# Attention scores on two row halves of the array, constant rows by transfer, and larger score units

## Chip, cores and metric

One Trainium2 chip, one of its cores. The metric is device time in microseconds for one launch; the median of three runs is told below. TensorE is called PE, VectorE DVE, ScalarE ACT, GpSimd POOL, and SP issues transfers (DMA).

## The reference

The input x is (2, 512, 128). Attention has 16 heads of 8 dimensions, with one extra key and value per batch made from `cond`, a causal mask, and an additive mask whose parts are given. Then come two layers of routed experts, each with a residual; the first takes the attention's output.

```python
k = concat([k_img, k_word]); v = concat([v_img, v_word])      # per head, 8 dims
scores = einsum('bhqd,bhkd->bhqk', q, k) / sqrt(8)
scores = where(kj <= qi + 1, scores, -10000) + mask
out = softmax(scores) @ v ; out = out @ c_proj_w + c_proj_b
x = x + experts_of_512_hidden(out, top 2 of 8)
x = x + experts_with_capacity(modulated(x), top 2 of 8)
```

## The kernel before, in words

**Rows of scores.** The scores are wanted in nearly full precision from bf16 products. Each of q and k is split into three bf16 parts, and six products of parts are stacked along the contraction: `ROWS` = 48 rows of a 128-row tile hold them (`Q_PART`, `K_PART`). Rows 64 to 66 of the key tile `kr` hold the mask's three parts against ones in the query tile `qr`; rows 96 to 98 of `qr` hold three parts of minus the row's maximum against ones in `kr`. The other rows are zero. ACT fills both tiles with these constants at the start (L752 to L760), ahead of two copies that PE waits for (`wqk`, `rows_own` L763). The parts of q and k are made by ACT and DVE, stored by SP to two DRAM tensors per batch (`store_parts` L481) and loaded as rows per group of four heads (`load_rows` L511); four slots serve eight groups, so groups 4 to 7 load the mask row and zeros again and wait for the slot (L514).

**Two passes.** For each group n (two batches x four groups) PE makes *first scores*, queries down (`score` L983): for each of four query tiles t and each pair of heads, a product of (t+1) x 128 columns and a mask product (identity times causal triangle, L995) into one of two pairs of PSUM banks. DVE reduces a pair of banks to maxima (L1485), combines them with the image key's scores and splits them in three (`maxima` L1428). PE transposes these (`maxT` L1053), DVE copies them (L1496), and SP writes them into rows of `qr` (`store_max` L524).

Then come *second scores*, keys down (`second_scores` L998): one image unit (k = 0, four column tiles, L1006) and eleven units per group, by chunk of 128 keys: four units of 512 columns (key chunk 0), four of 384, two of 2 x 256, one of 4 x 128, each head followed by its mask product L1016. They go to three banks in turn. ACT takes the exponential of each unit (L809, L816). PE multiplies by the values (`values` L1020) into bank 7 in column tiles of 32, one chunk after the other, ahead of them the image values (L1027). The sums are copied from bank 7 by ACT for groups 0 to 4 (`O_BY_ACT`, L798) and by DVE for 5 to 7 (L1475).

**Order.** The order is written out by `a_pieces`, `b_pieces` and `merged` (L336 to L377): iteration n holds the eight first-score pieces and a maxT of group n, merged with the second scores and values of group n - 2. Iterations 8 and 9 hold, in place of first scores, transposes and projection of batch 0 (`on`, `onT`, `aT`, `route`, `a`, `count`); batch 1's follow alone. All engines follow the same list. Piece i on the two bank pairs waits for DVE's release of piece i - 2 (L1048); a unit v waits for the exponential of unit v - 3:

```python
                v = s_index(n, k)
                to = bank(4 + v % 3)
                if v >= 3:
                    pe.wait_ge(exp_done, v - 2)
```

Between the pieces ACT and DVE split the experts' weights into a high and a low part: `high_part` L786 on ACT and `low_part` L1415 on DVE at unit numbers `high_at`, `low_at` (L442), fifteen within attention, about two per group, then three in the tail of batch 1. POOL loads the weights (L666) once the second group's rows have landed (L673), and clears two tensors.

**Queues.** SP: inputs, `store_parts(0)`, mask rows, rows of groups 0 and 1, `store_parts(1)`, rows of 2 and 3, then maxima and later rows (L531 to L546). POOL makes identity, triangles and index tables at the start, then the mask's parts (L657 to L660). After attention come routing, dispatch through DRAM and the experts.

## Time and profile before

| | |
|---|---|
| runs | 380.7, 380.99, 382.12 us; median 380.99 |
| profiled execution, first to last instruction (span) | 379.8 us; its own time beyond the span is not listed, the median of the runs lies 1.2 us above the span |
| busy share of the span | PE 76%, its weight loads 51%, DVE 69%, ACT 49%, POOL 33% |
| mean granted clock of PE | 0.886 |
| steps in time | preparation to 34.8 us, attention to 145, tail and routing to 165, first experts to 280, second experts to the end |

A shared line belongs to all instructions that a helper records. A timeline row gives the start and the length of an instruction or of a run of equal ones; matmuls are pipelined, so starts tell more than lengths. Idle time stands in brackets with what ended it.

### The profile page before, as it was taken

How to read it: one execution, taken by the hardware profiler on the slowest of the kernel's cores; microseconds unless marked ns; L12 is line 12 of the kernel's file. 1: busy time of each engine (PE TensorE's matmuls, PEld its weight loads, DVE VectorE, ACT ScalarE, POOL GpSimd, SP SyncE). 2: the span in 40 equal slices, each digit the busy share in tenths (PEclk: the TensorE clock that was granted, in tenths of full speed). 3: DMA queues.
4: the chain of work that ended last, by engine and by line, in shares of the span. 5: the costliest groups of instructions: out<-in, count | busy, mean ns of one | idle time of the engine just before them, and what ended most of it. 6: DMA issues, size and time to landing. Idle time of an engine off the chain costs nothing.

```text
span 379.8 us, 8168 instructions
## 1 busy us (share of the span) xinstructions
PE 289.4 (76%) x2765; PEld 194.1 (51%) x2765; DVE 262.9 (69%) x702; ACT 186.8 (49%) x413; POOL 124.9 (33%) x161
## 2 busy tenths in 40 slices
PE   2747669999998985579699999999916375599800
PEld 1346334444454543269698666666506343288700
DVE  4386867778887677779976777777675686278503
ACT  7333045678765773247645444445392216157502
POOL 8404000011101116771653322222220278037760
PEclk9975899999999998579999999999975669599975
DMA  5669990555331323542686111110002011412114
GB/s 162 260 186 268 310 378 19 148 156 160 102 112 59 114 65 98 163 167 80 212 232 190 42 31 30 30 29 16 23 26 99 14 49 43 104 44 61 43 39 166
DMA packets 23238, 43.07 MB, mean 113 GB/s; under 512 B 4173, under 2 KB 13612, under 8 KB 23070
## 3 DMA queue, kind: packets, MB, share of 16 engines
q0 software_dynamic: 8336, 26.47, 21.0%
q1 hardware_dynamic: 13758, 13.38, 13.4%
q10 hardware_dynamic: 1104, 2.70, 1.8%
q8 instruction: 24, 0.39, 0.4%
q14 instruction: 16, 0.13, 0.1%
HBM read 26.99 MB, written 15.30 MB: 111 GB/s over the span
## 4 chain that ended last, share of the span: by engine, by line
PE 50%; DVE 15%; POOL 11%; DMA 10%; issue 6%; ACT 5%; SPq 1%; ACTq 1%; POOLq 0%; DVEq 0%
PE pair L1164 10%; POOL y_rows L741 6%; PE bank L1013 5%; PE bank L1035 5%; PE pair L993 5%; DMA y_rows<-y_sb,id_lead 4%; POOL x_slots L687 4%; PE bank L1185 3%; PE pair L1134 3%; DVE mA L1485 2%; PE bank L1027 2%; PE bank L1174 2%; PE bank L1016 2%; PE pair L995 2%; DMA back<-y_rows 2%
## 5 line engine op out<-in xcount | busy, mean ns | idle before, releaser
L1485 DVE TENSOR_REDUCE mA<-pair 128x2 f32<-128x256 f32 (+3 forms) x64 | 50.9, 819 | 19.1 <-PE pair L995 18.9
L670 POOL DMA_DIRECT2D w_ring<-in_L_ffn_W_dram x24 | 18.4, 769 | 121.5 <-DVE w_sb L1425 102.7
L816 ACT ACTIVATE p_ring<-bank 128x512 f32<-128x512 f32 (+1 forms) x88 | 45.5, 578 | 21.2 <-PE bank L1016 21.2
L835 ACT ACTIVATE h<-pair,cols 128x128 f32<-128x128 f32 x108 | 30.7, 375 | 42.3 <-PE pair L1134 32.9
L687 POOL DMA_INDIRECT x_slots<-sent,slot x32 | 35.4, 1108 | 33.5 <-DVE slot L1739 19.2
L1164 PE MATMUL pair<-w_sb,h 128*128 x180 | 41.3, 379 | 0.0
L725 POOL DMA_INDIRECT y_rows<-y_sb,id_now x19 | 21.4, 1124 | 56.9 <-DVE y_sb L1633 40.2
L993 PE MATMUL pair<-kr,qr 128*128 128x128 bf16 (+3 forms) x128 | 33.4, 319 | 4.3 <-DVE mA L1485 3.3
L1013 PE MATMUL bank<-qr,kr 128*128 128x512 bf16 (+3 forms) x128 | 33.1, 302 | 0.5
L1425 DVE SCALAR_TENSOR_TENSOR w_sb<-w_ring,w_sb 128x1024 f16<-128x1024 f32 x24 | 29.2, 1216 | 0.2 <-ACT w_sb L789 0.2
L835 ACT ACTIVATE h<-bank,cols 128x128 f32<-128x128 f32 x76 | 21.7, 368 | 13.6 <-PE bank L1174 6.4
L995 PE MATMUL pair<-causal_a,identb 128*128 128x128 bf16 x128 | 26.7, 229 | 0.0
L1164 PEld LDWEIGHTS pair<-w_sb,h 128*128 128x128 f16 x180 | 17.6, 98 | 17.8
L993 PEld LDWEIGHTS pair<-kr,qr 128*128 128x128 bf16 x128 | 12.8, 102 | 26.9 <-issue 12.8
L789 ACT ACTIVATE w_sb<-w_ring 128x1024 f16<-128x1024 f32 x24 | 25.8, 1079 | 0.9 <-PE bank L1035 0.5
L1016 PE MATMUL bank<-causal_b,identb 128*128 128x128 bf16 x128 | 24.5, 219 | 0.0
L1035 PE MATMUL bank<-p_ring,v_sb 128*9 128x512 f32 (+3 forms) x256 | 23.2, 435 | 0.1
L1185 PE MATMUL bank<-w_sb,h 128*128 (+1 forms) x276 | 19.8, 219 | 3.1 <-DVE h L1622 2.9
L1134 PE MATMUL pair<-xgT,w_sb 128*128 128x128 f16 x276 | 19.5, 219 | 1.9 <-issue 1.5
L1290 PE MATMUL bank<-w_sb,hT 128*128 128x128 f16 (+1 forms) x288 | 19.2, 225 | 2.0 <-DVE hT L1790 2.0
L1134 PEld LDWEIGHTS pair<-xgT,w_sb 128*128 (+1 forms) x276 | 17.0, 98 | 5.4 <-issue 2.2
L1290 PEld LDWEIGHTS bank<-w_sb,hT 128*128 128x128 f16 (+1 forms) x288 | 17.7, 105 | 3.9 <-DVE hT L1790 2.5
(300 smaller groups left out, 615.8 us busy)
## 6 DMA issues: line engine op xcount, KB each, us to landing
w_ring<-in_L_ffn_W_dram POOLq DMA_DIRECT2D x24, 512.0 KB, 5.0
x_slots<-w_sb POOLq DMA_DIRECT2D x2, 2064.0 KB, 20.1
fc_sb<-in_L_ffn_c_fc_dram POOLq DMA_DIRECT2D x4, 512.0 KB, 5.9
cp_sb<-in_L_ffn_c_proj_dram POOLq DMA_DIRECT2D x4, 512.0 KB, 7.1
back<-y_rows SPq DMA_DIRECT2D x8, 256.0 KB, 3.2
kr<-k_rows SPq DMA_DIRECT2D x8, 204.0 KB
qr<-q_rows SPq DMA_DIRECT2D x8, 192.0 KB
x_slots<-w_sb ACTq DMA_DIRECT2D x1, 1290.0 KB, 6.7
```

Source lines behind the costliest of these rows:

```text
L687: pool.indirect_dma_start(dst, bass.IndirectOffsetOnAxis(ap=slots[:, k, b, r:r + 1], axis=0), row.bitcast(F16) if dst is x0_d else row, No ...
L816: act.activation(p_ring[:, w % P_RING, 0:width], bank(4 + v % 3)[:, 0:width], ACT.Exp).then_inc(exp_done, 1)
L835: ins = act.activation(to[:, c * P:(c + 1) * P], got[:, c * P:(c + 1) * P], ACT.Gelu, bias=cols[:, bass.ds(e * HC + (bias_row + c), 1)], s ...
L993: mm(to[:, 0:n_keys], qr[:, n % SLOTS, j, t * P:(t + 1) * P], kr[:, n % SLOTS, j, IMG:IMG + n_keys], start=True, stop=False)
L995: ins = mm(to[:, t * P:n_keys], identb[:, :], causal_a[:, :], start=False, stop=True)
L1013: mm(to[:, i * width:(i + 1) * width], kr[:, n % SLOTS, j0 + i, IMG + kc * P:IMG + (kc + 1) * P], qr[:, n % SLOTS, j0 + i, kc * P:], start ...
L1016: ins = mm(to[:, i * width:i * width + P], identb[:, :], causal_b[:, :], start=False, stop=True, skip_group_check=True)
L1035: ins = mm(bank(7)[32 * j:32 * j + HD + 1, kc * P:], v_sb[:, b, kc, g * G + j, :], p_ring[:, w % P_RING, i * width:(i + 1) * width], start ...
L1134: ins = mm(bank(1 + s)[:, m * P:(m + 1) * P], w1_all[wq][:, bass.ds(e * HID + m * P, P)], xgT[:, s, xq, :], start=(n == 0), stop=(n == len ...
L1164: ins = mm(bank(3), h1[:, s, hq, k * P:(k + 1) * P], w2_all[wq][:, bass.ds(e * (HC * HID) + k * HID, HID)], start=(k == 0 and n == 0), sto ...
L1290: ins = mm(bank(4 + e % 2)[0:k, t * P:t * P + D], hT[:, e % 2, hq, c, t * P:t * P + k], cp16[wq][:, e, c * D:(c + 1) * D], start=(c == 0 a ...
L1485: dve.tensor_reduce(mA[:, b, t, g * G + 2 * hp:g * G + 2 * hp + 2], got[:, :, 0:(t + 1) * P], AX_X, ALU.max).then_inc(a_used, 1)
```

## The change

Two heads of a pair now stand in rows 0 to 63 and 64 to 127 of `qr` and `kr`: 48 rows of parts, 3 of mask, 3 of maxima, 10 zero each. Scores and masks are products on 64 rows, each with its half of the array, into two banks. As a half holds only half of the identity, each half's mask takes two products (identity and a swapped identity, with triangles to match). The image columns become 64, so that both halves' image keys stand side by side. Eight slots, one per group, hold all constants from the start. The eleven units become ten of 512 columns, made and waited for in pairs; three chunks of values instead of four. The mask goes through DRAM; constants come by eight transfers on ACT's queue from a row that DVE makes; ACT copies all outputs.

```diff
+HALF = P // 2
+MASK_ROW = ROWS
+MAX_ROW = ROWS + 3
+END_ROW = ROWS + 6
+SLOTS = B * NG
+IMG = 64
+KEY_AT = (0, IMG // 2)
+KR_W = IMG // 2 + IMG + S
...
+    for segments in (((0, 0),), ((0, 1),), ((1, 0), (3, 0)), ((1, 1), (3, 1)), ((2, 0), (2, 1))):
+        out += [(half, segments) for half in range(2)]
...
+CHUNKS = (((0,), 0, 4), ((1, 3), 4, 8), ((2,), 8, 10))
-O_BY_ACT = 5
+O_BY_ACT = 8
...
+                    out[n] += [("s", n, k) for k in ([0] if kc == 0 else []) + chunk_units(kc)[::2]]
...
-        high_at = [8 + 6 * n for n in range(in_units)]
-        low_at = [v + 3 for v in high_at]
+        high_at = [3 + 3 * n for n in range(in_units)]
+        low_at = [v + 1 for v in high_at]
...
+                for half in range(2):
+                    rows = slice(HALF * half, HALF * half + ROWS)
+                    first = KEY_AT[half]
+                    heads = slice(g * G + half, (g + 1) * G, 2)
+                    sp.dma_start(qr[rows, n], q_rows_d[b][:, heads, :]).then_inc(qk_in[n], 16)
+                    sp.dma_start(kr[rows, n, :, first:first + IMG + S], k_rows_d[b][:, heads, :]
+                                 ).then_inc(qk_in[n], 16)
...
-                for m in range(3):
-                    sp.dma_start(qr[MAX_ROW + m:MAX_ROW + m + 1, n % SLOTS], mrow[m * G:(m + 1) * G, n % 2, :]
-                                 ).then_inc(max_in[n % SLOTS], 16)
+                for half in range(2):
+                    rows = slice(HALF * half + MAX_ROW, HALF * half + END_ROW)
+                    sp.dma_start(qr[rows, n], mrow[32 * half:32 * half + 3 * G // 2, n % 2, :]
+                                 ).then_inc(max_in[n], 16)
+            sp.wait_ge(mask_ready, 1)
+            sp.dma_start(mask_d.rearrange("b m t -> b (m t)"), mpart[:, :, :].rearrange("b m t -> b (m t)")
+                         ).then_inc(mask_out, 16)
             store_parts(0)
-            sp.wait_ge(filled, 2)
-            sp.wait_ge(trimmed, 1)
-            sp.wait_ge(mask_ready, 1)
-            load_mask(0, 0, SLOTS, masked)
+            sp.wait_ge(cleared, 1)
+            sp.wait_ge(mask_out, 16)
+            load_mask(0)
             rows_stored(0)
...
+            load_mask(1)
             rows_stored(1)
             for n in range(groups):
                 store_max(n)
-                if 0 < n and n + SLOTS - 1 < groups:
-                    load_rows(n + SLOTS - 1)
+                if n < NG:
+                    load_rows(n + NG)
...
-            step(pool.memset(fill[:, :], 0.0))
-            step(pool.memset(fill[MASK_ROW:MASK_ROW + 3, 1:2], ONES2))
-            pool.memset(fill[MAX_ROW:MAX_ROW + 3, 2:3], ONES2).then_inc(fill_ready, 1)
-            pool.memset(zero_row[:, :], 0.0)
+                         (onesb, 1.0), (hmask, 1.0), (swap, 0.0), (causal_as, 0.0), (causal_bs, 0.0)):
+            for t in (HALF, -HALF):
+                last = pool.affine_select(out=swap[:, :], in_=swap[:, :], compare_op=ALU.not_equal, fill=1.0,
+                                          base=t, pattern=[[-1, P]], channel_multiplier=1)
+            for half in range(2):
...
+                pool.affine_select(out=causal_as[rows, :], in_=causal_as[rows, :], compare_op=ALU.is_ge, fill=MASKED,
+                                   base=first, pattern=[[-1, P]], channel_multiplier=1)
+                step(pool.affine_select(out=causal_bs[rows, :], in_=causal_bs[rows, :], compare_op=ALU.is_ge,
+                                        fill=MASKED, base=-first, pattern=[[1, P]], channel_multiplier=-1))
...
-            act.wait_ge(fill_ready, 1)
-            for t, col in ((qr, 1), (kr, 2)):
...
+            act.wait_ge(row_ready, 1)
+            act.wait_ge(zeroed, 1)
+            act.wait_ge(cleared, 1)
+            for half in range(2):
+                row, first = HALF * half, KEY_AT[half]
+                act.dma_start(qr[row + MASK_ROW:row + MAX_ROW].rearrange(whole),
+                              in_row[:, :, IMG:].broadcast_to([3, wide, S])).then_inc(filled, 16)
+                act.dma_start(kr[row + MAX_ROW:row + END_ROW, :, :, first:first + IMG + S].rearrange(whole),
+                              in_row.broadcast_to([3, wide, IMG + S])).then_inc(filled, 16)
+                for t, first_row in ((qr, MAX_ROW), (kr, END_ROW)):
...
+                    act.dma_start(to.rearrange(whole),
+                                  zeros[0:HALF - first_row, 0:S].bitcast(BF16).rearrange("p (o t) -> p o t", o=1)
+                                  .broadcast_to([HALF - first_row, wide, S])).then_inc(filled, 16)
+            act.wait_ge(wqkv_in, 16)
+            act.copy(wqk[:, :, :].rearrange("p i (d h) -> p i d h", h=H),
...
+                for i in range(2):
+                    act.wait_ge(s_done, v + i + 1)
+                    w = p_index(n, k + i)
+                    if w >= P_RING:
+                        act.wait_ge(pv_done, chunk_of(w - P_RING) + 1)
+                    act.activation(p_ring[:, w % P_RING, :], bank(4 + (v + i) % 3), ACT.Exp
+                                   ).then_inc(exp_done, 1)
...
+                for part_no in range(3):
+                    for half in range(2):
+                        rows = slice(HALF * half, HALF * (half + 1))
+                        to = a_bank(("score", n, t, hp))[:, half, :]
+                        if part_no == 0:
+                            first = KEY_AT[half] + IMG
+                            mm(to[:, 0:n_keys], qr[rows, n, hp, t * P:(t + 1) * P],
+                               kr[rows, n, hp, first:first + n_keys], start=True, stop=False,
+                               tile_position=(HALF * half, 0))
+                            continue
+                        own = half == part_no - 1
+                        ins = mm(to[:, t * P:n_keys], (identb if own else swap)[rows, :],
+                                 (causal_a if own else causal_as)[rows, :], start=False, stop=(part_no == 2),
+                                 tile_position=(HALF * half, 0))
...
+                    for jj in range(G // 2):
+                        ins = mm(to[HALF * jj:HALF * (jj + 1), :], kr[:, n, jj, 0:IMG], qr[:, n, jj, :],
+                                 start=True, stop=True, tile_position=(0, HALF * jj))
...
+                if v >= 2:
+                    pe.wait_ge(exp_done, v - 1)
...
+                            to = bank(4 + (v + half) % 3)
...
+            dve.memset(key_row[:, :], 1.0)
+            dve.memset(kr[:, :, :, 0:KR_W - S].rearrange("p s j t -> p (s j) t"), 0.0).then_inc(cleared, 1)
             dve.memset(zeros[:, :], 0.0).then_inc(zeroed, 1)
+            dve.wait_ge(zeroed, 1)
+            dve.memset(key_row[:, 1:IMG], 0.0).then_inc(row_ready, 1)
```

The second scores' products follow the same form as the first ones': per segment a score and two masks, each for both halves, then one signal per half.

## Rows read from the trace of the kernel before

**Rows 1.** Table by stages: length; busy PE, PEld, DVE, ACT, POOL; clock, DMA.
```profile
103.02:114.59 11.57, 11.50 (x107) 5.31 (x107) 9.24 (x17) 8.24 (x16) 1.45 (x3) 1.00 0.36 113
```

**Rows 2.** PE's timeline, steady period: start, length, line, operation, shapes, count.
```profile
91.29 1.08 PE L1027 MATMUL bank<-pimg,vimg_bd 128*128 128x512 f32 x2
...
93.28 0.34 PE L993 MATMUL pair<-kr,qr 128*128 128x384 bf16 x1
93.45 0.22 PE L995 MATMUL pair<-causal_a,identb 128*128 128x128 bf16 x1
93.50 0.33 PE L993 MATMUL pair<-kr,qr 128*128 128x384 bf16 x1
...
96.73 0.22 PE L1016 MATMUL bank<-causal_b,identb 128*128 128x128 bf16 x1
96.88 0.62 PE L1035 MATMUL bank<-p_ring,v_sb 128*9 128x256 f32 x8
97.43 0.23 PE L993 MATMUL pair<-kr,qr 128*128 128x128 bf16 x1
...
97.61 0.22 PE L995 MATMUL pair<-causal_a,identb 128*128 128x128 bf16 x1
97.76 0.40 PE L1007 MATMUL bank<-qr,kr 128*32 128x512 bf16 x4
98.09 0.39 PE L1013 MATMUL bank<-qr,kr 128*128 128x512 bf16 x1
```

**Rows 3.** Timeline of PE's weight loads, the same period.
```profile
97.43 0.10 PEld L993 LDWEIGHTS pair<-kr,qr 128*128 128x128 bf16 x1 [0.43 <-issue]
97.44 0.10 PEld L995 LDWEIGHTS pair<-causal_a,identb 128*128 128x128 bf16 x1
```

**Rows 4.** DVE's timeline, a steady period: reduction and low weight part.
```profile
96.54 1.23 DVE L1485 TENSOR_REDUCE mA<-pair 128x2 f32<-128x1024 f32 x1 [0.52 <-PE pair L995]
97.68 1.22 DVE L1425 SCALAR_TENSOR_TENSOR w_sb<-w_ring,w_sb 128x1024 f16<-128x1024 f32 x1
```

**Rows 5.** ACT's timeline, a steady period: high weight part and exponentials.
```profile
99.18 1.06 ACT L789 ACTIVATE w_sb<-w_ring 128x1024 f16<-128x1024 f32 x1
100.13 1.57 ACT L816 ACTIVATE p_ring<-bank 128x512 f32<-128x512 f32 x3
```

**Rows 6.** ACT's timeline, start of the kernel (ACTq is its queue of transfers).
```profile
6.83 0.60 ACTq L771 DMA_DIRECT2D x_slots<-w_sb  x1
...
7.78 3.92 ACT L755 ACTIVATE kr<-fill 128x4352 f32<-128x4352 f32 x1
11.72 0.41 ACT L763 COPY rows_own<-rows_sb 3x128 f32<-3x128 f32 x1
15.69 0.62 ACT L779 CAST part<-q 128x512 bf16<-128x512 f32 x1 [3.55 <-DVE q L1335]
```

**Rows 7.** POOL's timeline, start of the kernel.
```profile
11.97 1.14 POOL L660 TENSOR_TENSOR mpart<-mres,mpart 2x512 bf16<-2x512 f32 x1
...
32.45 3.13 POOL L670 DMA_DIRECT2D w_ring<-in_L_ffn_W_dram  x4 [18.77 <-DMA kr<-k_rows]
```

**Rows 8.** The chain that ended last, in order of time.
```profile
47.59 4.80 DMA qr<-mrow
```

**Rows 9.** PE's timeline: first score, first full iteration, the last iterations.
```profile
34.82 0.26 PE L993 MATMUL pair<-kr,qr 128*128 128x128 bf16 x1 [0.67 <-issue]
...
59.69 0.38 PE L993 MATMUL pair<-kr,qr 128*128 128x512 bf16 x1
...
117.19 0.38 PE L993 MATMUL pair<-kr,qr 128*128 128x512 bf16 x1
...
121.84 0.33 PE L1057 MATMUL pair<-identb,mp 128*12 128x128 bf16 x3 [1.21 <-DVE mp L1447]
...
142.93 1.16 PE L1035 MATMUL bank<-p_ring,v_sb 128*9 128x256 f32 x16
```

**Rows 10.** ACT's timeline after the last values.
```profile
144.16 3.02 ACT L789 ACTIVATE w_sb<-w_ring 128x1024 f16<-128x1024 f32 x3 [0.53 <-PE bank L1035]
```

More of the change, by code:

```diff
@@ L82, in score_units @@
     out = []
-    for kc in range(KC):
-        heads = 1 if kc < 2 else kc if kc == 2 else 4
-        out += [(kc, heads, j) for j in range(0, G, heads)]
+    for segments in (((0, 0),), ((0, 1),), ((1, 0), (3, 0)), ((1, 1), (3, 1)), ((2, 0), (2, 1))):
+        out += [(half, segments) for half in range(2)]
     return out
@@ L294, in build @@
         max_in = [sem(f"max_in{n}") for n in range(SLOTS)]
+        masked = [sem(f"masked{b}") for b in range(B)]
         sent0, tx_done, xgT_ready, mm1_done, gelu1_done, h1_ready, mm2_done, gelu2_done, h2_ready, \
@@ L406, in chunk_of, with s_piece @@
             n, k = divmod(w, NU)
-            return n * KC + UNITS[k][0]
+            return n * NCH + [c for c in range(NCH) if k < CHUNKS[c][2]][0]
+        def s_piece(n, k):
+            return n * (NU // 2 + 1) + (k + 1) // 2
         def table(eng, row, first, n):
@@ L449, in lows_before @@
             at = schedule.index(piece)
-            return sum(1 for p in schedule[:at] if p[0] == "s" and s_index(*p[1:]) in low_at)
+            return sum(1 for p in schedule[:at] if p[0] == "s" and s_piece(*p[1:]) in low_at)
         block = ctx.enter_context(nc.Block())
@@ L1000, in second_scores @@
                 v = s_index(n, k)
-                to = bank(4 + v % 3)
-                if v >= 3:
-                    pe.wait_ge(exp_done, v - 2)
                 if k == 0:
-                    pe.wait_ge(max_in[n % SLOTS], 48 * (n // SLOTS + 1))
-                    for j in range(G):
-                        ins = mm(to[32 * j:32 * (j + 1), :], kr[:, n % SLOTS, j, 0:IMG], qr[:, n % SLOTS, j, :],
-                                 start=True, stop=True, tile_position=(0, 32 * j))
-                    return ins
@@ L1010, in second_scores @@
-                kc, heads, j0 = UNITS[k - 1]
-                width = S - kc * P
-                for i in range(heads):
-                    mm(to[:, i * width:(i + 1) * width],
-                       kr[:, n % SLOTS, j0 + i, IMG + kc * P:IMG + (kc + 1) * P], qr[:, n % SLOTS, j0 + i, kc * P:],
-                       start=True, stop=False, skip_group_check=True)
-                    ins = mm(to[:, i * width:i * width + P], identb[:, :], causal_b[:, :],
-                             start=False, stop=True, skip_group_check=True)
@@ new lines, in second_scores @@
+                    return
+                if v >= 2:
+                    pe.wait_ge(exp_done, v - 1)
+                segments = UNITS[k - 1][1]
+                for no, (kc, jj) in enumerate(segments):
+                    width = S - kc * P
+                    at_col = 0 if no == 0 else S - width
+                    for part_no in range(3):
+                        for half in range(2):
+                            rows = slice(HALF * half, HALF * (half + 1))
+                            to = bank(4 + (v + half) % 3)
+                            if part_no == 0:
+                                first = KEY_AT[half] + IMG + kc * P
+                                mm(to[:, at_col:at_col + width], kr[rows, n, jj, first:first + P],
+                                   qr[rows, n, jj, kc * P:], start=True, stop=False,
+                                   tile_position=(HALF * half, 0), skip_group_check=True)
+                                continue
+                            own = half == part_no - 1
+                            ins = mm(to[:, at_col:at_col + P], (identb if own else swap)[rows, :],
+                                     (causal_b if own else causal_bs)[rows, :], start=False,
+                                     stop=(part_no == 2), tile_position=(HALF * half, 0), skip_group_check=True)
+                            if part_no == 2 and no == len(segments) - 1:
+                                ins.then_inc(s_done, 1)
@@ L1022, in values @@
+            def values(n, c):
                 b, g = divmod(n, NG)
[L1023 to L1024 removed]
+                pe.wait_ge(exp_done, s_index(n, chunk_units(c)[-1]) + 1)
+                if c == 0:
                     if n:
@@ L1056, in _ @@
                     for t in range(KC):
-                        ins = tr(to[0:3 * G, t * P:(t + 1) * P], mp[:, t, :, :].rearrange("p m h -> p (m h)"),
-                                 identb[:, :])
+                        for half in range(2):
+                            ins = tr(to[32 * half:32 * (half + 1), t * P:(t + 1) * P], mp_pad[:, t, half::2], identb[:, :],
+                                     tile_position=(0, 32 * half))
                 elif kind == "on":
```

167 lines of the change are left out of this document (76 added, 91 removed).

## The prediction, made before the change was run

> **What bounds the kernel now.** I read the table by stages first, to find where TensorE (PE) is full, then the timelines of the engines over one period of that stage, then the start and the end of attention, where the change also works. In the steady part of attention one group of four heads takes 11.57 us: PE is busy 11.50 of it, VectorE (DVE) 9.24, ScalarE (ACT) 8.24, at a granted clock of 1.00 [rows 1]. So PE sets this stage, and the next limit, DVE, stands 2.3 us below it.
>
> PE's timeline shows what it spends. A 384-column score starts 0.17 us before the mask product behind it, and that one 0.05 before the next score [rows 2]: starts are spaced by columns over 2.4 GHz, about 0.055, 0.11, 0.16 and 0.215 us for 128 to 512 columns. First and second scores each hold 16 score products and 16 masks per group: 4 x (0.055 + 0.11 + 0.16 + 0.215) + 16 x 0.055 = 3.05 us, twice. The four image scores of 512 columns take 0.33 us together, as they stand in four column tiles. Image values plus the first chunk of values take 1.99 us (91.29 to 93.28) [rows 2]. Before a product in another tile form the spacing is 0.15 instead of 0.055 (96.73 to 96.88, 97.61 to 97.76): a switch costs some 0.1 us, and another 0.1 is in the 0.55 us of the 256-column values and the 0.33 of the image scores [rows 2].
>
> **The scores, per period.** Two heads now share the array, each in a half of 64 rows. A score pair costs one score's time if the halves overlap; each half needs two mask products, so a pair costs N columns + 2 x 128 instead of 2 x (N + 128). First scores: 2 x 0.54 + 16 x 0.055 = 1.96 us instead of 3.05, second scores the same: 2.2 us of PE work gone. No row of before shows row halves. The bounds: one after the other, 3.92 us each (+0.87 instead of -1.09), or wholly together. The nearest rows are the four image scores, together 0.40 us long where one alone of that width is 0.38 to 0.39, and weight loads that start 0.01 us apart [rows 2, 3]; neither issue nor loading stands in the way, so I take the pair of 128 columns at 0.06 to 0.07 us, near the lower end.
>
> The Trainium skill, page "TensorE: Matmul & The Clock Gate", section "Measured speedup vs the span model", gives 3.07x for four row tiles; the same loss on two tiles would be an estimate of 1.54x, that is 0.071 us for the 128-column pair. No run here shows it yet; by it the sum below would be the same within 0.5 us.
>
> **What is late next.** PE work falls to about 8.5 to 8.9 us per period, under DVE's 9.24, so the period is now set by the order of waits. I step through it, with t = 0 where PE starts the first 512-key pair (a6); lengths are a reduction's 1.23 for 1024 elements (shorter ones by their keys), 1.13 spacing for DVE's low weight part, 1.06 for ACT's high part, 0.485 spacing and 0.6 length for an exponential of 512 [rows 4, 5].
> - PE runs a6, units 9+10, a7 and the joined values chunk to 2.2; DVE reduces a6 and a7 from 0.53 to 2.89. The image unit ends at 2.8; the second 128-key pair waits for a7's reduction, 2.95.
> - Units 1+2 run to 3.47. Units 3+4 need two free banks of three, so they wait for the first exponential, 3.67 to 4.27: 0.6 us of PE lost. The leftover values end at 5.54.
> - DVE does two short reductions and the maxima to 4.13, a low part to 5.26, the first 256-key reduction to 5.92. The transposed maxima need that bank: PE waits from 5.54 to 5.98.
> - Units 5+6 run 6.40 to 6.86. ACT meanwhile does exponentials to 5.84, the output copy to 6.31, a high part to 7.26, and the first exponential of units 5+6 to 7.86. Units 7+8 wait for it: PE lost again 0.8.
> - Units 7+8, one pair, image values with values chunk 0 (2.1): the next a6 starts at 10.75.
>
> With pairs at 0.07 instead of 0.06 us this becomes 10.9. So of 2.2 us of work only about 0.67 us per period arrives. Ten exponentials instead of eleven save ACT one spacing, which is idle time now.
>
> **The start.** Today ACT fills both tiles in order: the second fill starts at 7.78 and lasts 3.92, and only then, at 11.72, comes the copy that PE's column transposes wait for [rows 6]. Instead DVE clears a strip and the zeros, to about 4.5 us; ACT issues eight transfers at about 0.6 [rows 6], or less, to 8.9, then probably the table load that stood ahead of the fills, then two copies: done near 11.1 instead of 12.13, 1.05 us sooner. Bounds: 0 if the issues are dearer, 2.3 if no table load stands there. Image columns grow from 32 to 64, 0.15 us over the casts of this chain: net 0.9. GpSimd's (POOL's) mask parts end at 13.11 today; six selects more, one memset less put that about 1.2 later. SP now waits for it ahead of the first store, which ACT's cast at 15.69 releases [rows 6, 7]: covered, unless the start gains over 1.5 (16.3 less the 14.3 and half a microsecond of issue). Behind it are all stores and loads of rows. SP's queue grows by eight load issues over four groups, 4.8 us at 0.6; half of them are behind group 1's loads, and groups 2 and 3 are needed only after two groups of reductions. POOL's weight loads and clears, which wait for group 1's loads, move back with them; their first reader is ACT's high part in the first full iteration. PE's and DVE's new waits for the constants (2 halves x 26 rows x 16 KB, 0.85 MB) are covered: issued by 8.9, read from 34.
>
> The first two groups run on DVE's reductions with short PE gaps, PE partly at the half clock; shorter pairs give about 0.6 us (bounds -0.6 if serial, 1). The first maxima go out by two transfers instead of three, one issue of 0.6 less; their landing, 4.80 us after the last issue, ends at 52.39 and releases the first image unit [rows 8]. So this unit starts 0.9 + 0.6 + 0.6 = 2.1 us sooner.
>
> **The ends.** In the first full iteration, from the image unit to a6 takes 52.4 to 59.69, 7.3 us [rows 8, 9]; the new order, with its two waits for exponentials and a high part in front of units 5+6, takes by the same stepping 7.8: +0.5. Then five periods: -3.35. From the last a6 (117.19) PE needs 4.65 us to the last maxima (121.84, 1.21 of it waiting for DVE [rows 9]); now 3.7, since pairs reach DVE sooner: -0.9.
>
> The last two iterations hold no first scores but transposes and the projection, on the whole array. Each such piece now stands between row-tiled scores. Second scores save 2 x 1.09; some 22 switches at the 0.1 of the column tiles [rows 2] cost as much. The Trainium skill, "TensorEngine Tiling (Array Packing)", section "Key Properties", says that a change of tiling mode drains the array; by it the sum stands, where row forms that switch for nothing, which no row here excludes, would give 2.7 us more. With waits for exponentials behind high parts (0.9 and 1.4) against the wait for DVE's output copies that goes, stepping gives 23.3 us from 121.84 to the last values instead of 22.25 (to 144.09 [rows 9]): +1.05. Finally ACT, which starts its high parts at 144.16 [rows 10], copies the last output first; DVE's low part ahead of the first normalisation waits for that: +0.4.
>
> Sum: -2.1 + 0.5 - 3.35 - 0.9 + 1.05 + 0.4 = -4.4 us. After attention the chain runs unbroken through routing and experts, so it moves one to one. The profiled span is 379.8, the median of the runs 380.99, 1.2 above it; 379.8 - 4.4 + 1.2 = **376.6 us**.
>
> **The rivals.**
> 1. *The halves don't overlap* (slower). For: no row shows row tiles. Against: column tiles overlap in the same trace. PE work becomes 12.4 us, with today's half microsecond of waits 12.9 per period: five times +1.33, about 0.9 more in each of three other iterations, 1.2 in the first groups, the switches and the tail as above, the start still 1.5 better: about 390. It decides from a 128-column pair of 0.11 us, where the period is 11.5 and the gain about gone.
> 2. *Overlap, but no gain*: pairs near 0.1 us, or waits on the three banks longer than stepped: 379 to 383.
> 3. *The waits yield*: if PE runs ahead of ACT and DVE, the period falls to DVE's 9.24 plus its steps, 9.6: five times 1.97 instead of 0.67, about 370.
> 4. *The start moves the other way*: group 1's rows land only at 32.45 and the first score starts at 34.82 [rows 7, 9], 2.4 us of slack; doubled issues and the constants could use it up and put PE 2 us behind the forecast: 378.5 to 381.
>
> **How the numbers follow.** Forecast 0.58, rival 1 0.08, rival 2 0.17, rival 3 0.10, rival 4 0.07. A measurement of this kernel tells about 0.5% (1.9 us). Faster by more takes the forecast, rival 3 and a little of 4, less the forecast's slow end: 0.68. Same takes most of 2 and 4: 0.18. Slower takes 1 and the rest: 0.14. The range goes from 371.5 (a start better by 1.4, the period at 10.2) to 382.5 (rival 2); it leaves out rival 1 and most of rival 3.
>
> **What would show it.** Right: starts of two halves within some 0.01 us, 128-column pairs 0.06 to 0.07 apart; a period of 10.7 to 11.1 with PE under 90% busy, waiting for exponentials ahead of units 3+4 and 7+8 and for a reduction ahead of the maxima; the first score near 33.9, the first image unit near 50.3; gaps of 0.1 around each transpose of the last iterations. Wrong: a period over 11.5, or PE waiting for loads of rows ahead of the first score.

## The result: slower, and the profile after the change

The changed kernel takes 391.06 us (median of 4 runs, 390.58 to 391.41) against 380.85 us (4 runs, 379.18 to 382.12): a ratio of 1.0258, 95% interval 1.021 to 1.0305. The forecast was 376.6, its range 371.5 to 382.5. The profiled execution took 391.41 us, its span is 389.7, 9.9 more than before. Runs of one kernel differ by up to 8 us, so ratios are of fast runs alone, and traces, each of one run, are compared up to the end of the last values: from there on they take 235 to 237 us, but 232 to 233 in two experiments (clears in the loop, added matmuls).

Landmarks on TensorE's (PE's) timeline show where the 9.9 us lie:

| us from the span's start | before | after | difference of the stretch | forecast |
|---|---|---|---|---|
| first score | 34.82 | 44.69 | +9.87 | -0.9 |
| first image unit | 52.43 | 64.03 | +1.73 | -1.2 |
| first pair of 512 keys behind it (a6) | 59.69 | 72.97 | +1.68 | +0.5 |
| last a6, five periods on | 117.19 | 126.76 | -3.71 | -3.35 |
| last maxima transposed | 121.84 | 130.61 | -0.80 | -0.9 |
| end of the last values | 144.09 | 153.56 | +0.70 | +1.05 |

From there to the span's end it is 235.7 us before and 236.1 after. So the attention loop gained what was forecast, and everything ahead of it lost.

The start first. ScalarE's (ACT's) timeline of after; ACTq rows are transfers that it issues, with the time of the issue.

```profile
4.70 1.39 ACTq L779 DMA_DIRECT2D qr<-key_row  x1
6.12 0.74 ACTq L781 DMA_DIRECT2D kr<-key_row  x1
6.89 0.91 ACTq L785 DMA_DIRECT2D qr<-w_sb  x1
7.83 2.57 ACTq L785 DMA_DIRECT2D kr<-w_sb  x1
10.43 2.78 ACTq L779 DMA_DIRECT2D qr<-key_row  x1
...
18.13 2.24 ACTq L785 DMA_DIRECT2D kr<-w_sb  x1
20.40 1.28 ACT L789 ACT_TABLE_LOAD   x1 [20.40 <-issue]
21.69 0.65 ACT L789 COPY wqk<-wqkv 128x256 f32<-128x256 f32 x1
22.36 0.41 ACT L793 COPY rows_own<-rows_sb 3x128 f32<-3x128 f32 x1
```

The eight issues last from 4.70 to 20.4, 15.7 us where the forecast had 4.4 (4.5 to 8.9): the first three go at 0.7 to 1.4, the others stand 2.2 to 2.8 each. The copy that PE's transposes need, at 11.72 before [rows 6], comes at 22.36.

Stretches of after: length; busy PE, PEld, DVE, ACT, POOL; granted clock, DMA share, GB/s.

```profile
14.00:18.00 4.00, 0.00 (x0) 0.00 (x0) 0.00 (x0) 0.00 (x0) 0.87 (x1) 1.00 0.17 27
...
50.00:64.00 14.00, 6.68 (x68) 2.90 (x64) 9.73 (x19) 0.00 (x0) 0.00 (x0) 0.50 1.04 377
64.03:72.97 8.94, 8.43 (x86) 4.12 (x86) 5.34 (x10) 5.77 (x10) 0.39 (x1) 0.65 0.39 152
91.64:102.39 10.75, 9.10 (x140) 4.39 (x140) 9.22 (x17) 8.18 (x15) 1.44 (x2) 1.00 0.45 139
```

While ACT stands in its issues, from 14 to 18, the DMA engines are busy 0.17 of their time and move 27 GB/s: the transfers are slow without filling anything. From 50 to 64, while the first maxima are made and stored, the DMA engines are full (1.04, 377 GB/s), and PE's granted clock is 0.50, the lower of its two levels. The maxima land 7.57 us after their last issue, where it was 4.80 [rows 8]; from the chain that ended last:

```profile
56.41 7.57 DMA qr<-mrow
```

The last row of the stretches answers to [rows 1]: a period of 10.75 in place of 11.57, PE busy 9.10 in place of 11.50.

PE's timeline of after, at the points the prediction names.

```profile
22.83 0.26 PE L967 MATMUL pair<-ident,rows_own 3*128 3x3 f32 x1 [15.06 <-ACT rows_own L793]
...
44.69 0.29 PE L1028 MATMUL pair<-kr,qr 64*128 64x128 bf16 x2 [0.70 <-issue]
...
64.03 0.64 PE L1047 MATMUL bank<-qr,kr 128*64 128x512 bf16 x2 [4.71 <-DMA qr<-mrow]
...
83.73 0.39 PE L1028 MATMUL pair<-kr,qr 64*128 64x512 bf16 x2
83.96 0.22 PE L1033 MATMUL pair<-causal_a,identb 64*128 64x128 bf16 x1
83.96 0.27 PE L1033 MATMUL pair<-causal_as,swap 64*128 64x128 bf16 x2
84.02 0.22 PE L1033 MATMUL pair<-causal_a,identb 64*128 64x128 bf16 x1
84.07 0.27 PE L1063 MATMUL bank<-qr,kr 64*128 64x256 bf16 x2
...
88.04 0.39 PE L1063 MATMUL bank<-qr,kr 64*128 64x512 bf16 x2 [0.46 <-ACT p_ring L848]
89.75 0.40 PE L1116 MATMUL pair<-identb,mp_pad 128*32 128x128 bf16 x8 [0.44 <-DVE mA L1551]
91.64 0.34 PE L1063 MATMUL bank<-qr,kr 64*128 64x384 bf16 x2 [0.66 <-ACT p_ring L848]
...
130.61 0.40 PE L1116 MATMUL pair<-identb,mp_pad 128*32 128x128 bf16 x8 [1.59 <-DVE mp_pad L1513]
...
135.47 0.22 PE L1068 MATMUL bank<-causal_b,identb 64*128 64x128 bf16 x1
135.62 0.33 PE L1126 MATMUL pair<-ident,on_sb 128*128 128x128 f32 x1
136.74 0.34 PE L1063 MATMUL bank<-qr,kr 64*128 64x384 bf16 x2 [0.79 <-ACT p_ring L848]
...
148.46 0.34 PE L1063 MATMUL bank<-qr,kr 64*128 64x384 bf16 x2 [1.20 <-ACT p_ring L848]
```

Two scores of 512 columns are together 0.39 long, what one was alone [rows 2]; the next product starts 0.23 later, and the two mask pairs behind take 0.055 each (83.96, 84.02, 84.07). The halves overlap wholly. The three waits of the stepping are there: 0.46 ahead of units 3+4, 0.44 ahead of the maxima, 0.66 ahead of units 7+8. In the last iterations a transpose on the whole array starts 0.15 behind a mask pair (135.47, 135.62) where mask pairs take 0.055: the 0.1 of a switch, as forecast.

### The profile page after: what moved, and what is told of

It reads as the page before. It is cut to its first block, busy times and chain, and to the rows that moved or that the text cites. A ratio compares the mean times of both kernels' runs of the same rounds, so it can differ in the third digit from the quotient of the medians.

```text
span 389.7 us, 8718 instructions
## 1 busy us (share of the span) xinstructions
PE 277.8 (71%) x3037; PEld 189.5 (49%) x3037; DVE 262.6 (67%) x703; ACT 180.7 (46%) x406; POOL 123.0 (32%) x165
## 3 DMA queue, kind: packets, MB, share of 16 engines
q0 software_dynamic: 8336, 26.47, 20.4%
## 4 chain that ended last, share of the span: by engine, by line
PE 39%; DVE 17%; DMA 10%; POOL 10%; issue 9%; ACT 8%; ACTq 5%; SPq 1%; POOLq 0%; DVEq 0%
PE pair L1223 9%; POOL y_rows L760 6%; DVE mA L1551 5%; POOL x_slots L706 4%; DMA y_rows<-y_sb,id_lead 4%; PE bank L1244 3%; PE pair L1193 3%; ACT p_ring L848 3%; PE bank L1063 2%; PE bank L1093 2%; PE bank L1081 2%; ACTq L785 2%; DMA qr<-mrow 2%; DMA back<-y_rows 2%; PE pair L1028 2%
## 5 line engine op out<-in xcount | busy, mean ns | idle before, releaser
L848 ACT ACTIVATE p_ring<-bank 128x512 f32<-128x512 f32 x80 | 43.5, 598 | 21.6 <-PE bank L1068 21.0
L867 ACT ACTIVATE h<-pair,cols 128x128 f32<-128x128 f32 x108 | 30.6, 374 | 41.7 <-PE pair L1193 33.9
L706 POOL DMA_INDIRECT x_slots<-sent,slot x32 | 33.3, 1041 | 35.3 <-DVE slot L1805 19.2
L1028 PE MATMUL pair<-kr,qr 64*128 64x128 bf16 (+3 forms) x128 | 22.4, 346 | 4.6 <-DVE mA L1551 3.3
L1063 PE MATMUL bank<-qr,kr 64*128 64x512 bf16 (+3 forms) x128 | 19.2, 315 | 8.3 <-ACT p_ring L848 8.1
L1093 PE MATMUL bank<-p_ring,v_sb 128*9 128x512 f32 (+3 forms) x256 | 21.7, 434 | 0.2 <-ACT p_ring L848 0.2
L1033 PE MATMUL pair<-causal_a,identb 64*128 64x128 bf16 x128 | 20.6, 247 | 0.0
L1033 PE MATMUL pair<-causal_as,swap 64*128 64x128 bf16 x128 | 20.1, 247 | 0.0
L1676 DVE TENSOR_SCALAR h<-h 128x512 f16<-128x512 f32 x23 | 9.9, 431 | 14.0 <-ACT h L867 13.9
```

Of the source, the lines that this page charges most:

```text
L706: pool.indirect_dma_start(dst, bass.IndirectOffsetOnAxis(ap=slots[:, k, b, r:r + 1], axis=0), row.bitcast(F16) if dst is x0_d else row, No ...
L848: act.activation(p_ring[:, w % P_RING, :], bank(4 + (v + i) % 3), ACT.Exp).then_inc(exp_done, 1)
L867: ins = act.activation(to[:, c * P:(c + 1) * P], got[:, c * P:(c + 1) * P], ACT.Gelu, bias=cols[:, bass.ds(e * HC + (bias_row + c), 1)], s ...
L1028: mm(to[:, 0:n_keys], qr[rows, n, hp, t * P:(t + 1) * P], kr[rows, n, hp, first:first + n_keys], start=True, stop=False, tile_position=(HA ...
L1033: ins = mm(to[:, t * P:n_keys], (identb if own else swap)[rows, :], (causal_a if own else causal_as)[rows, :], start=False, stop=(part_no ...
L1093: ins = mm(bank(7)[32 * j:32 * j + HD + 1, kc * P:], v_sb[:, b, kc, g * G + j, :], p_ring[:, w % P_RING, at_col:at_col + width], start=Fal ...
```

## The experiments

The changed kernel as predicted is "after" below. Letters name theories and rivals of the expectations. Ratios are to the kernel before, run beside each, with 95% intervals.

### 1. The constants by activations

```diff
-            for half in range(2):
-                act.dma_start(qr[row + MASK_ROW:row + MAX_ROW].rearrange(whole),
...
+            flat = qr[:, :, :, :].rearrange("p s j t -> p (s j t)").bitcast(F32)
+            act.activation(flat, fill[:, 0:1].broadcast_to([P, flat.shape[1]]), ACT.Identity,
+                           bias=fill[:, 1:2]).then_inc(filled, 1)
             act.wait_ge(wqkv_in, 16)
             act.copy(wqk[:, :, :].rearrange("p i (d h) -> p i d h", h=H),
...
+            keys = kr[:, :, :, KR_W - S:].rearrange("p s j t -> p (s j) t").bitcast(F32)
...
+                act.activation(to, fill[0:to.shape[0], 0:1].rearrange("p (o t) -> p o t", o=1).broadcast_to(to.shape),
+                               ACT.Identity, bias=fill[0:to.shape[0], 2:3]).then_inc(filled, 1)
```

> Theory A (ScalarE stands behind its own issues): the eight transfers of constants, issued one behind the other on ScalarE's queue from 4.70 to 20.40, hold up the copies of weights and rows that TensorE waits for. With the constants written by ScalarE's activations (one fill of 128x4096 32-bit words, the copy of the weights, the second fill of 128x4096 and three small ones), TensorE's first weights matmul comes at about 12.7 in place of 22.83, the first score at 35 in place of 44.69, and the time falls by at least the same 9.5 us, to 381.5; to 378 if the late maxima and the half clock of the first iteration go with the late start. Rival B (the row halves or the switches between tile sizes cost the time behind the first score): the first score comes back to 35 as well, but the time stays at 386 or above. Leaves out nothing.

The columns 1 and 2 of `fill` hold ones in the rows of the mask and of the maxima, zero elsewhere. Measured 382.32 us, ratio 1.000 (0.9967 to 1.0032). First transposes at 13.08, first score 35.44, first image unit 53.80. So the eight transfers are the loss, and rival B falls. What is left over against before in this profile is +0.6 to the first score, +0.8 to the image unit and +2.4 to a6 (63.42), which the loop's gain pays back.

### 2. The same eight transfers from another queue

```diff
             pool.tensor_tensor(mpart[:, 2, :], mres[:, :], mpart[:, 1, :], ALU.subtract).then_inc(mask_ready, 1)
+            pool.wait_ge(row_ready, 1)
...
+                pool.dma_start(qr[row + MASK_ROW:row + MAX_ROW].rearrange(whole),
...
-                act.dma_start(qr[row + MASK_ROW:row + MAX_ROW].rearrange(whole),
```

> The eight transfers unchanged, but issued by GpSimd behind its parts of the mask (about 15 us) in place of ScalarE. Theory A (the cost is ScalarE's standing behind the issues): ScalarE's copies come at 7 to 8.5, ahead of where they stood before the change (behind the first fill), the first weights matmul at about 8.7, the first score at 31.4, 13 us sooner than after the change and 3.4 sooner than before it; the time is 374.5 to 378. Rival C (the transfers themselves load the DMA queues, whoever issues them): the stores and loads of the rows between 14 and 31 us stretch by as much, or the constants end only after 35; first score at 38 or later, time 384 or more.

Measured 397.34 us, ratio 1.0357 (1.0284 to 1.043): worse than after. ACT's copies came at 5.19 and 7.47, as theory A said, and PE was ready at 29.6; but SyncE's queue (SPq) and PE show:

```profile
21.04 14.46 SPq L503 DMA_DIRECT2D k_rows<-part  x3
...
45.15 0.29 PE L1028 MATMUL pair<-kr,qr 64*128 64x128 bf16 x2 [15.55 <-DMA kr<-k_rows]
```

Three stores of rows needed 14.46 us to issue, where three needed 2.21 after the change; PE waited 15.55 for rows. Rival C holds: the transfers hold up whatever is in the queues with them, whoever issues them. POOL itself issued the eight at some 0.60 each (15.19 to 20.2). Theory A is half of the truth: on ACT's queue the slow transfers hold the engine that issues them, on POOL's they hold the stores of others.

### 3. What makes them slow: six, long runs, half

Six in place of eight (scores over 54 rows):

```diff
-                for t, first_row in ((qr, MAX_ROW), (kr, END_ROW)):
+                for t, first_row in ((qr, MAX_ROW),):
```

> After, with six transfers of constants in place of eight: the two that put zeros into the ten spare key rows are left out, and the products of the halves take 54 rows in place of 64. Counted as transfers (each 2.2 to 2.8 us once the queue is full): issues end at about 15.6 in place of 20.40, first score at 40, time 386.4. Counted as bytes (320 of 940 KB go): issues end at about 15, first score at 39.4. Rival F (the four transfers from three rows hold the queue, the zeros go beside them): issues end at 18 to 20, first score at 42 or later, time 388.5 or more.

Measured 388.04 us, ratio 1.0116 (1.0076 to 1.0155): issues end at 14.78, first score 39.87. Rival F falls; count and bytes are not told apart.

Eight, but the zeros in long runs:

```diff
+                    n_runs = 2 if t is qr else 4
+                    long = to.shape[1] // n_runs
...
-                                  .broadcast_to([HALF - first_row, wide, S])).then_inc(filled, 16)
+                                  .broadcast_to([HALF - first_row, n_runs, long])).then_inc(filled, 16)
```

> After, with the same eight transfers, but the four that carry zeros write their rows in long runs (two of 8 KB per row in the queries, four of 4.75 KB in the keys) in place of sixteen of 1 KB; the bytes are the same or more. Theory G (each transfer covers 3, 10 or 13 rows, the rows stand on a few DMA engines, and the number of packets per row, 128 over the eight, sets the time): 76 packets per row are left, issues end at 4.7 + 15.7 x 76/128 = 14 in place of 20.40, first score at about 38.5, time 385. Rival H (the bytes per row, or a fixed cost of each transfer, set it): issues still end at 19 to 21, first score at 44 or later, time 389 to 391.

Measured 393.25 us, ratio 1.0295 (1.0205 to 1.0386): issues end at 20.77, first score 45.84. The packets of ACT's queue from 4 to 23 us, from the queue table of the trace (packets, MB, share of 16 engines), first after, then this run:

```profile
q10 hardware_dynamic: 1232, 1.06, 37.0%
```

```profile
q10 hardware_dynamic: 664, 1.07, 39.6%
```

Half the packets, the same bytes, the same time (both windows take in a little of other transfers of that queue). Theory G, mine, falls.

Eight with half the bytes, eight more later:

```diff
-            wide = SLOTS * G // 2
+            wide = NG * G // 2
...
+            constants(0, filled)
             act.wait_ge(wqkv_in, 16)
...
+            constants(NG, filled_b)
             act.wait_ge(parts_ready, 2 * B)
```

> After, with the eight transfers cut to the first four slots (half the bytes and packets of each row), and eight more for the other four slots issued by ScalarE behind its last cast of the start. The run with long packets left two things: Theory M (a transfer takes as long as the bytes that go to one row, about 16 KB at 2.2 us): the first eight end at 4.7 + 15.7/2 = 12.5 in place of 20.40, first score at 37 to 38. Rival N (a fixed cost of each such transfer, whatever its size): the eight still end at 18 to 20.4 and the first score comes at 42 or later. The time is read only beside that: the second eight run among the row loads and may delay the first image unit.

Measured 393.59 us (2 runs), ratio 1.0318 (1.0274 to 1.0362); its last four issues of the first eight on ACT:

```profile
8.61 0.77 ACTq L783 DMA_DIRECT2D qr<-key_row  x1
9.41 1.13 ACTq L785 DMA_DIRECT2D kr<-key_row  x1
10.58 1.09 ACTq L790 DMA_DIRECT2D qr<-w_sb  x1
11.70 1.49 ACTq L790 DMA_DIRECT2D kr<-w_sb  x1
```

They end at 13.19, 8.5 us in place of 15.7, and the first score is at 38.34. Theory M holds against N: the time goes with the bytes. That it is the bytes of a row, not the sum over rows, follows from the issues behind the third in the changed kernel: 2.2 to 2.8 us each, though the transfers carry 48 and 54 KB (three rows) or 160 and 208 KB (ten and thirteen). Six transfers of 16 KB per row and two of 18 make 132 KB, in 15.7 us some 8.4 GB/s for a row; half of it in 8.5 us, 7.8: estimates, as the last transfers land after their issue. All eight also read from as many rows as they write; which side counts isn't shown. The second eight then ran among the row loads: PE waited 6.93 for rows and 5.50 for the maxima, and the gain was gone.

The share of 0.17 of 16 engines, above, is 2.7 engines, and half of the transfers cover three rows. The Trainium skill, page "DMA: Bandwidth & Descriptors", section "Why a DMA increments its semaphore by 16 and not by 1", says that one transfer is split over the largest number of engines up to 16 that divides the slowest dimension of both its sides; three rows would get three. The trace agrees in the share; it doesn't show which engines they are.

### 4. The late maxima

```diff
+            pool.wait_ge(max_in[0], 32)
             for h in range(2):
                 pool.dma_start(x0_clear[h], zeros[:, 0:run].rearrange("p (o c) -> p o c", o=1).broadcast_to(
```

> After, with the clears of the expert slots (4.1 MB, issued by GpSimd at 46.39) made to wait for the landing of the first group's maxima; nothing else. Theory D (the first maxima land late because they queue with those clears): the landing takes some 2.5 us in place of 7.57, the first image unit comes at about 59.5 in place of 64.03 and the time falls by 4.5 to 386.5. Rival E (the weights' 2 MB and the row loads fill the queues anyway): the first image unit comes at 62.5 or later and the time is 389.5 to 391.

Measured 388.60 us, ratio 1.0151 (1.009 to 1.0212). PE's image units of the first two groups:

```profile
59.50 0.64 PE L1048 MATMUL bank<-qr,kr 128*64 128x512 bf16 x2
...
72.22 0.41 PE L1048 MATMUL bank<-qr,kr 128*64 128x512 bf16 x2 [0.23 <-DMA qr<-mrow]
```

The first comes at 59.50 without a wait: theory D holds for it. Of these 4.5 us the time shows 2.5, not all as D had it: the iteration behind it took 9.97 (a6 at 69.47) in place of 8.94, and 1.0 more is lost behind the last a6 (27.79 to the last values in place of 26.80).

Then both edits of the start, one after the other. The fills in ACT's idle gaps:

```diff
+            fill_q(0)
             act.wait_ge(rows_in, 16 * 9)
...
                 act.copy(part[:, n, 0, 0:w], src).then_inc(hi_ready, 1)
+                if n == 0:
+                    fill_q(SLOTS // 2)
+                if n == 2:
+                    fill_k()
```

> The constants by activations again, as in the run with fills, but placed where ScalarE is idle: the two copies first with half of the queries' fill between them, the other half behind the first cast, the keys' fill behind the third cast (a gap of 4.88). Theory A (what stands ahead of the two copies on ScalarE moves the first score one to one): first score at 31.5 to 32.3 in place of 35.44, time 3.3 below the run with fills, 379. Rival: the fills only push the casts, first score at 34 or later; or the first image unit stays with the transfers ahead of the maxima at 53 and the time stays at 381 to 382.

Measured 381.31 us, ratio 0.997 (0.9933 to 1.0006): only 1 us below the first run, which the intervals don't tell apart, and the rival says why.

```profile
31.44 0.29 PE L1046 MATMUL pair<-kr,qr 64*128 64x128 bf16 x2 [0.70 <-issue]
...
53.62 0.64 PE L1065 MATMUL bank<-qr,kr 128*64 128x512 bf16 x2 [7.55 <-DMA qr<-mrow]
```

The first score came 4.0 sooner than in the first run, the image unit 0.2: it waits for the queues, not for PE. With the clears moved into the loop as well:

```diff
             for n in range(W_RING, by_count[0]):
                 load_weights(n)
+                if n in (W_RING + 2, W_RING + 4):
+                    clear((n - W_RING) // 2 - 1)
```

> The run with the fills in the gaps, with the two clears of the expert slots issued later, one each behind the third and the fifth later load of weights, when the attention loop runs. Theory D (the first maxima queue behind them): PE's wait for the maxima ahead of the first image unit (3.73 in the run with fills) goes, and no later image unit gets one; time 3.5 below the run with the fills in the gaps. Rival: the clears hold up the maxima of later groups or the row loads instead (waits for transfers of over 0.3 ahead of later image units), and the time falls by under 1.5.

Measured 375.39 us, ratio 0.982 (0.9738 to 0.9902), 6 below the run before it. The image unit comes at 46.76, 6.9 sooner, with 1.03 of wait left, and no later one waits for maxima. The three later runs with this start have it at 47.09 to 47.37.

### 5. The clock

```diff
                 ins.then_inc(a_done, 1)
+                if kind == "score" and arg[0] < LAG:
+                    for _ in range(4):
+                        mm(bank(4)[:, 0:P], identb[:, :], identb[:, :], start=True, stop=True)
```

> The same, with four matmuls of 128 columns on constant data into an unused bank behind each score pair of the first two groups (added work, its result unread), so that TensorE has less idle time there. Theory I (the granted clock stays at 0.50 through the first two groups and the first full iteration since TensorE stands idle more than before the change, and the half clock makes the first full iteration 8.9 to 10 long in place of 7.3): the granted clock is back at 1.00 before the first image unit, image unit to a6 falls to 7.3 to 7.8, time 2 to 3 below the run without them. Rival J (the clock is not tied to that, or the iteration is long for another reason): the clock returns no sooner, the added matmuls cost up to 1 us, time the same or up to 1 above.

Measured 373.57 us, ratio 0.9775 (0.9696 to 0.9855). Stretches of the run without the added matmuls, then with them:

```profile
35.00:40.00 5.00, 3.69 (x36) 1.59 (x36) 4.74 (x11) 0.00 (x0) 0.00 (x0) 0.50 1.02 328
40.00:45.00 5.00, 3.49 (x32) 1.47 (x32) 4.55 (x7) 0.00 (x0) 0.00 (x0) 0.50 0.91 241
```

```profile
35.00:40.00 5.00, 4.77 (x52) 2.63 (x50) 4.07 (x5) 0.00 (x0) 0.00 (x0) 0.69 1.03 330
40.00:45.00 5.00, 4.32 (x70) 2.62 (x66) 4.71 (x13) 0.00 (x0) 0.00 (x0) 1.00 0.97 246
```

Without them the clock stays at 0.50; with them PE is busy 4.77 us in place of 3.69 from 35 to 40, the clock rises there (0.69) and is 1.00 in the next stretch. Theory I holds in kind. In size it is less: image unit to a6 takes 8.17 in place of 9.02, not 7.3 to 7.8, first score to a6 24.02 in place of 25.05. One microsecond, which the two intervals don't tell apart.

### 6. The period

```diff
-  high_at = [3 + 3 * n for n in range(in_units)]
+  high_at = [4 + 3 * n - n % 2 for n in range(in_units)]
```

> The run with the added matmuls, with every second high part of the weights moved on ScalarE from ahead of the exponentials of units 5+6 to ahead of those of units 7+8 (and its low part on VectorE one step later with it). Theory K (TensorE's wait of 0.66 ahead of units 7+8 stands behind that high part, as the prediction stepped it): the wait falls to 0.2 or less, and the period from 10.76 to 10.3 to 10.5 unless VectorE's low part then holds the maxima's transposes; over five periods 1 to 2 us less, 371.5 to 372.5. Rival L (the banks and the order of the exponentials set the period, not the place of the high part): the wait moves to another unit, period 10.7 to 10.9, time the same within 0.5 us.

Measured 378.74 us, ratio 0.9897 (0.9863 to 0.993), 5 above the run it edits.

```profile
58.74 0.23 PE L1049 MATMUL pair<-kr,qr 64*128 64x128 bf16 x2 [1.23 <-DVE mA L1572]
...
63.44 0.34 PE L1084 MATMUL bank<-qr,kr 64*128 64x384 bf16 x2 [0.41 <-ACT p_ring L869]
```

The wait ahead of units 7+8 fell from 0.66 to 0.41, but VectorE's (DVE's) low part, which moved along, now stands ahead of a reduction that PE waits 1.23 for: a period of 11.65 (image units at 57.10 and 68.75). Neither theory had that place. The next two periods, 12.34 and 12.06, also hold waits of 0.61 and 1.03 for maxima: the clears were issued 4 us ahead of the maxima's stores (70.21 and 74.34, 81.86 and 86.00). So ACT's part alone was moved; DVE's parts keep their places in the period, each half a period later:

```diff
+  high_at = [min(5 + 3 * n - 2 * (n % 2), 45) for n in range(in_units)]
+  low_at = [min(7 + 3 * n, 47) for n in range(in_units)]
```

> The run with the added matmuls, with ScalarE's high part moved from ahead of the exponentials of units 5+6 to ahead of those of units 9+10, where ScalarE stood idle (2.10 and 1 us), and VectorE's low parts left at the steps of the period where they stood (each a half period later after its high part), since the run that moved a low part as well put it between two reductions. Theory K (the high part ahead of units 5+6 makes TensorE's wait of 0.66 ahead of units 7+8): the wait falls to 0.3 or less, the period from 10.76 to 10.3 to 10.5, the time 1.3 to 2.3 below the run with the added matmuls: 0.972 to 0.975 of the kernel before in place of 0.9775. Rival L (banks and reductions set the period): waits of the same sum turn up elsewhere, period 10.7 to 10.8, ratio 0.977 to 0.979.

Measured 374.30 us, ratio 0.9798 (0.9749 to 0.9847): no gain. Its image units:

```profile
57.10 0.41 PE L1068 MATMUL bank<-qr,kr 128*64 128x512 bf16 x2
...
67.73 0.41 PE L1068 MATMUL bank<-qr,kr 128*64 128x512 bf16 x2
...
79.91 0.41 PE L1068 MATMUL bank<-qr,kr 128*64 128x512 bf16 x2 [1.59 <-DMA qr<-mrow]
...
92.36 0.41 PE L1068 MATMUL bank<-qr,kr 128*64 128x512 bf16 x2 [1.22 <-DMA qr<-mrow]
...
102.69 0.41 PE L1068 MATMUL bank<-qr,kr 128*64 128x512 bf16 x2
```

Periods without a wait for maxima take 10.63 (57.10 to 67.73) and 10.33 (92.36 to 102.69, behind one in which PE had waited), where it was 10.76; the wait ahead of units 7+8 is 0.41 in both, and K had 0.3 or less. So theory K has the direction; its full size isn't shown. Two other periods are 12.18 and 12.45: the clears of the slots, issued here at 71.66 and 83.66, stand 0.5 and 0.9 us ahead of the maxima's stores (72.19, 84.59), which land after 6.82 and 6.83 us, and give it back. With the clears elsewhere it wasn't tried.

### 7. The kernel before with the same start

```diff
                 act.copy(part[:, n, 0, 0:w], src).then_inc(hi_ready, 1)
+                if n == 0:
+                    fill_rows(qr, SLOTS // 2, SLOTS, 1)
+                if n == 2:
+                    fill_rows(kr, 0, SLOTS, 2)
...
+                if n in (W_RING + 2, W_RING + 4):
+                    clear((n - W_RING) // 2 - 1)
```

> The kernel before, with the two edits of the start that the changed kernel got: the copies ahead of the fills with the fills in ScalarE's gaps, and the clears of the expert slots issued in the attention loop. It tells what of the gain belongs to the row halves. Theory O (the halves are worth what the loop's periods show, five times 0.74 and 0.8 at its end, less 1.2 behind it): this kernel comes 2 to 3.5 above the run with the added matmuls, at 375.5 to 377. Rival P (the start's edits are the whole gain): it comes at 373 to 374.5, no slower than that run.

Measured 379.42 us, ratio 0.9944 (0.9912 to 0.9977). This is 4 to 6 above the runs with the halves, but it is no clean comparison: its image unit gained 4.85 (47.58), and then two periods took 13.40 and 12.96 in place of 11.57, the first with 1.77 of wait for maxima behind a clear. Without those 3.2 us it would stand near 376, where theory O put it. Rival P falls either way. The equal start is that of the run without added matmuls, 375.39: 4.0 us below, 0.8 without those 3.2; in the traces the last values end 6.1 apart (142.46 and 136.39), 2.9 without them. What the halves are worth isn't settled closer; the periods alone tell 3.7.

## Why the prediction was wrong

**The start failed, at one step**: "ACT issues eight transfers at about 0.6 [rows 6], or less, to 8.9". The 0.6 came from a transfer out of 128 rows. These go to 3, 10 or 13 rows and last by the bytes of a row, so ACT stood 2.2 to 2.8 us in each issue behind the third, 15.7 in all. The copies were done at 22.8 in place of 11.1 and the first score came at 44.69 in place of 33.9: 10.8 us, the larger part of the 14.5 by which the forecast missed. The first run of the experiments, without these transfers, takes back 2.6% of the time and shows that they were the loss. The bounds, "0 if the issues are dearer, 2.3 if no table load stands there", missed it as well: the dear end was put at no gain, though nothing excluded a loss. Rival 4 had the right sign, but another place, the row loads, and 2 us of size.

**The first image unit** was to move with the first score, its landing of 4.80 taken along [rows 8]. After, the landing took 7.57 and PE waited 4.71. The unit hangs on the queues: with 4.0 us of earlier scores it moved by 0.2 (the fills in the gaps), without the clears by 6.9. Of the 0.6 for shorter pairs 0.5 was there: without its wait for maxima the unit would have stood 14.63 behind the first score, 15.15 before.

**The first full iteration** took 8.94, not 7.8. The stepping assumed the full clock; its mean here was 0.65. Since pairs are shorter and the reductions are not, PE was less busy in the first groups and kept the lower level to about 70 us, six us behind the first image unit, where before it had the upper one from about 40 us on. With the added matmuls, at 1.00, the iteration takes 8.17: 0.8 of the miss is clock, 0.4 the stepping.

**The period was right in its size and its places of waiting**: 10.76 against 10.75, with waits of 0.46, 0.44 and 0.66 against 0.6, 0.44 and 0.8. With the high part elsewhere the last of them fell to 0.41.

**The ends** held within a few tenths: -0.80 against -0.9, +0.70 against +1.05, +0.4 against +0.4 behind the last values. The switches of 0.1 were there, and the waits for exponentials behind high parts were 0.79 and 1.20 against 0.9 and 1.4. From the first a6 on, the forecast was -2.8 us and the trace shows -3.4.

**The rivals**: rival 1 had the number, about 390, but not the cause: the halves overlap wholly (128-column pairs 0.06 apart, 85.92 and 85.98, where it decided from 0.11), and the period fell, where it had 12.9. Rival 2 had a smaller gain in the loop, which the trace gave in full. Rival 3 had PE's waits yield by themselves; they stayed.

## What to carry to other kernels

Price a transfer between a few rows of SBUF by the bytes of a row, not by its kilobytes or its issue: here 16 KB into each of three rows cost over 2 us of queue, and ACT, which issued eight of them, stood still with all its work behind them. When a start gets shorter, look for what else gates the next step: it moved the first image unit by 0.2 us until the clears were out of its queue. With the fills in ACT's gaps, the clears later and PE kept busy the changed kernel takes 373.57 us, ratio 0.9775, faster than both kernels; the 17.5 us to the changed kernel as it was lie ahead of the loop (first a6 at 55.42 against 72.97), whose period is the same 10.76.

## What was not expected of the hardware

A transfer into few rows moved about 8 GB/s per row, with half as many packets as before too, while the DMA engines' share was 0.17. Two halves of 64 rows cost what one full product of the same width costs (0.39 us each at 512 columns). With shorter pairs PE came later to its upper clock: with 3.69 us busy from 35 to 40 the granted clock was still 0.50 in the five us behind; with 4.77, by added matmuls, it was 1.00 there, and in the kernel before, with 4.50, it was 0.94.
